# Moving one SiLU ahead of sixteen tap products in ScalarE's order, in a chunked state-space layer

### Which function is being tuned?

```python
# B = 4, S = 1024 steps, D_MODEL = 512, D_INNER = 1024, D_STATE = 16
xr, gate = split(x @ W_in.T, 2)
xr = xr + cond[:, None, :]
xc = silu(causal_depthwise_conv(xr, W_conv) + b_conv)       # 4 taps
xn = (xc - mean(xc)) / sqrt(var(xc) + 1e-5) * ln_g + ln_b
Bm, Cm, dt = split(xn @ W_xproj.T, 3)
dt = tanh(dt @ W_dt.T + b_dt) * 0.01
Ad = 1 - dt * tanh(A_log)
Bd = Bm * minimum(norm(xn), 1)
for t in range(S):
    h = clip(h * Ad[t] + Bd[t] * xn[t], -10, 10)            # h: batch x state x channel
    y[t] = sum_over_state(C[t] * h)
out = x + (y + D * xn) * silu(gate) @ W_out.T
```

### What was edited?

In ScalarE's order for a chunk, the SiLU of the first half of chunk k+3 is issued just ahead of the tap products of its second half. Before, it came after these, the second D products, the middle part of the split inputs and the copy of the output product. No instruction is added or removed, and no other engine's program changes.

```diff
@@ -926,6 +926,7 @@
                 if scan:
                     rows_out(k, 0)
                 if front1:
+                    silu(k + 3, 0, cv)
                     taps_of(k, 1)
                 if front2b:
                     times_d(k, np_, 1)
@@ -933,8 +934,6 @@
                     middle(k)
                 if back:
                     product_out(k - 1, np_)
-                if front1:
-                    silu(k + 3, 0, cv)
                 if front2b:
                     gates(k, 0, np_)
                 if front1:
```

### What does the profiler show before the change?

The page is one execution under the profiler, slowest core; times in us unless marked ns, Lnnn a source line. Parts: engine busy times, 40 slices in busy tenths (PEclk is TensorE's granted clock), DMA queues, the critical chain, the costliest instruction groups (busy, mean ns, idle before and its releaser), DMA issues.

```text
span 1520.3 us, 31050 instructions
## 1 busy us (share of the span) xinstructions
PE 1446.5 (95%) x9824; PEld 878.7 (58%) x9824; DVE 1395.5 (92%) x2540; ACT 970.5 (64%) x2439; POOL 892.4 (59%) x777
## 2 busy tenths in 40 slices
PE   6689999999999999999999999999999999999885
PEld 6665665566666555666655566665556666554331
DVE  4599999999999999999999999999999999999993
ACT  5776666676766667676676766667676676765110
POOL 2156666667666666766666676666667666665111
PEclk8799999999999999999999999999999999999986
DMA  6333332333332233333223333332333333323300
GB/s 211 71 59 72 72 69 67 72 81 66 79 78 68 66 69 80 67 79 80 67 66 68 82 68 76 82 68 66 67 84 66 76 84 68 69 61 75 71 15 21
DMA packets 159936, 110.46 MB, mean 73 GB/s; under 512 B 74864, under 2 KB 142704, under 8 KB 159744
## 3 DMA queue, kind: packets, MB, share of 16 engines
q1 hardware_dynamic: 159872, 109.73, 32.3%
HBM read 32.10 MB, written 8.39 MB: 27 GB/s over the span
## 4 chain that ended last, share of the span: by engine, by line
DVE 73%; PE 15%; issue 8%; ACT 3%; DMA 0%; POOL 0%; POOLq 0%; SPq 0%; DVEq 0%; ACTq 0%
DVE w L1119 38%; DVE g L1124 30%; PE b_bank L375 4%; PE y_ps L415 2%; PE xb L400 2%; PE a_bank L375 2%; ACT taps L716 2%; PE o_ps L438 1%; PE o_ps L452 1%; DVE u L1019 1%; PE a_bank L391 1%; PE o_ps L514 0%; DVE var L989 0%; PE o_ps L431 0%; ACT d_xn L736 0%
## 5 line engine op out<-in xcount | busy, mean ns | idle before, releaser
L1119 DVE SCALAR_TENSOR_TENSOR w<-g,par,xb 128x512 f32<-128x512 f32 x1024 | 765.3, 747 | 36.5 <-PE xb L400 0.5
L1124 DVE TENSOR_SCALAR g<-w 128x512 f32<-128x512 f32 x1024 | 551.5, 539 | 25.8
L415 PE MATMUL y_ps<-g,cw 128*32 128x512 f32 x2048 | 278.0, 615 | 5.3 <-DVE g L1124 5.1
L438 PE MATMUL o_ps<-w_out_s,yg 128*128 128x512 f32 x512 | 276.6, 636 | 3.4 <-POOL yg L1157 3.4
L375 PEld LDWEIGHTS b_bank<-x_t,w_in_s 128*128 128x128 f32 x1920 | 236.7, 193 | 71.0 <-issue 70.8
L716 ACT ACTIVATE taps<-b_bank,vec_s 128x128 f32<-128x128 f32 x960 | 253.3, 412 | 34.3 <-PE b_bank L375 34.3
L234 POOL TENSOR_TENSOR cv<-taps 128x512 f32<-128x512 f32 x61 | 73.5, 1205 | 339.2 <-ACT xc L709 278.6
L375 PE MATMUL b_bank<-x_t,w_in_s 128*128 128x128 f32 x1920 | 261.6, 283 | 0.0
L400 PE MATMUL xb<-xs,uw 64*128 64x512 bf16 x1024 | 225.1, 436 | 21.1 <-DVE w L1119 20.8
L400 PEld LDWEIGHTS xb<-xs,uw 64*128 64x128 bf16 x1024 | 73.1, 139 | 213.7 <-DVE w L1119 102.0
L237 POOL TENSOR_TENSOR cv<-cv,taps 128x512 f32<-128x512 f32 x122 | 153.2, 1256 | 9.6
(11 more groups left out here) (117 smaller groups left out, 1700.2 us busy)
## 6 DMA issues: line engine op xcount, KB each, us to landing
xs<-parts SPq DMA_DIRECT2D x512, 128.0 KB
x_in<-x_d SPq DMA_DIRECT2D x32, 256.0 KB
x_gin<-x_d SPq DMA_DIRECT2D x32, 256.0 KB
uw<-u_turned SPq DMA_DIRECT2D x512, 4.0 KB
x_res<-x_d SPq DMA_DIRECT2D x32, 256.0 KB
out_d<-o_sb SPq DMA_DIRECT2D x32, 256.0 KB
w_in_s<-w_in_d SPq DMA_DIRECT2D x4, 512.0 KB, 7.5
w_in_s<-w_in_d SPq DMA_DIRECT2D x1, 2048.0 KB, 15.6
```

The lines of the kernel that those rows point to most:

```text
L415: mm = pe.matmul(y_ps[32 * c:32 * c + 32, :], cw[grp][:, 32 * s:32 * s + 32], g[:, t % RING, :], start=(r == 0), stop=(r == 3), tile_posit ...
L438: mm = pe.matmul(o_ps[:, :], yg[:, B * jh:B * jh + B, :], w_out_s[:, jh, :], start=(jh == 0), stop=(jh == NT - 1))
L1119: dve.scalar_tensor_tensor(out=w[:, :], in0=g[:, (t - 1) % RING, :], scalar=par[kp][:, 0, t:t + 1], in1=xb[t % XB][:, :], op0=ALU.mult, op ...
L1124: dve.tensor_scalar(g[:, t % RING, :], w[:, :], LIM, -LIM, ALU.min, ALU.max).then_inc(clipped, 1)
```

### How fast was the old version?

| | before |
|---|---|
| median of the runs | 1522.62 us |
| lowest and highest | 1520.76, 1523.3 us |
| the profiled execution's own time | 1522.12 us |
| its span in the profile | 1520.3 us |
| TensorE matmul busy | 1446.5 us (95%) |
| VectorE busy | 1395.5 us (92%) |
| ScalarE busy | 970.5 us (64%) |
| GpSimd busy | 892.4 us (59%) |
| chain that ended last | DVE 73%, PE 15%, issue 8%, ACT 3% |

### What was predicted before the run?

VectorE's recurrence, 32 dependent steps a chunk, sets the end. D products 1.25 us late, less 0.26 us margin, cost about 1.0 us in each of 29 chunks: 29 us, no refund, giving 1551 us, range 1536 to 1560.

### Faster or slower?

The kernel now needs 2.2% more time.

The change made the kernel 2.2% slower: 1555.41 us (1554.61 to 1556.15) against 1521.84 us of before beside it, a ratio of 1.0219 with a 95% interval of 1.0206 to 1.0232.

A forecast was written before the change was run, and what follows sets the result against it.

The forecast's parts named there:

- The slip on ScalarE: ScalarE, second half's taps and D products: moved SiLU and table load end near 733.56, so they slip 1.2 to 1.4 us.
- The stall a chunk: VectorE's recurrence at step 26's broadcast pair: loses 1.25 us of delay less 0.26 us of margin, about 1.0 us.
- The count: VectorE's recurrence: the loss of about 1.0 us comes in each of 29 chunks, 29 us.
- few more: TensorE's later broadcast pairs: where they stay late, a few more us are lost.
- No refund: ScalarE's removed work and GpSimd's second convolution, some 4 us sooner, give nothing back; VectorE has no other wait to shorten.
- contention with GpSimd: VectorE's clips: where GpSimd works while VectorE is stopped, a few us of slowed clips may come back.
- The rival that put the time at 1518 us: VectorE's clips slowed less, or more room on TensorE: nothing stalls, about 1518 us; chances 0.06 faster, 0.08 no change.

### Why was the prediction right, and where its steps were off?

The prediction said that the kernel would be slower, at 1551 us in a range of 1536 to 1560. It measured 1555.41 us. VectorE's recurrence goes through 32 steps in each chunk of time, and TensorE fills the banks that it reads, a pair of steps at a time.

**The main cause.** The SiLU and its table load, put ahead of the second half's tap products, made ScalarE finish the second D products later. TensorE's gate product needs the bank that these free, and the broadcast pair for step 26 of the recurrence stands behind the gate product. VectorE, which had waited 0.5 us in the whole kernel for these pairs, waits 33.2 us after the change, and the span grew by 32.6 us. Five useless copies of 2.55 us in place of the SiLU, with the SiLU left where it was, gave as large a loss (1559.45 us, 38.6 us over before). The moved SiLU with the D products ahead of the taps gave nearly all of it back (1522.52 us).

**The slip on ScalarE was right, if a little large.** The prediction laid 1.28 us of table load and 1.14 us of SiLU against 1.05 us of idle time, put the slip of taps and D products at 1.2 to 1.4 us, and reckoned on with 1.25 us. Measured from the copy of `y_row`, the taps began at 1.64 us before the change (732.19 less 730.55) and at 2.83 us after it (750.86 less 748.03): a slip of 1.19 us. The D products slipped by 1.15 us (from 5.65 to 6.80 us), and the gate product by as much (from 737.51 less 730.55, 6.96 us, to 756.14 less 748.03, 8.11 us).

**The stall a chunk was right, but by two small misses that cancel.** Before, the pair for step 26 was finished, by its modelled end, 0.26 us before its use. The prediction took that off a delay of 1.25 us and got about 1.0 us a chunk. The delay measured 1.15 us, and of the margin only about 0.15 us was there to use: after the change the pair ends at 757.66 and the recurrence, which waits for it, starts at 757.77, so 0.11 us of the 0.26 us goes to the hand-over. Measured from the copy of `y_row`, step 26 began 0.99 us later than before (8.75 to 9.74 us); the 1.04 us of idle time in the view holds a gap of 0.04 us that was there before too. The copies of 2.55 us say the same: there the D products slipped by 1.31 us and step 26 by 1.16 us.

**The count was nearly right.** The prediction took 29 chunks. The trace has the stall in 28, the first chunk being free of it, and in some it is longer, up to 1.17 us: 30.2 us in all, against 29 us predicted. The "few more" that the prediction left open, for pairs of TensorE that stay late, came to 12 further waits of 3.0 us together. They are not at steps 28 and 30, the next pairs, but 11 of them at step 8 of a chunk. In the case looked at, the one 19 us behind the stall, TensorE had worked without a gap since the gate product.

**No refund was right, and for the reason given.** What the change frees on ScalarE lies in front of a wait for TensorE, which took 4.25 us in the chunk after, against 1.79 us before. The convolution starts 4.1 us sooner (7.18 us behind the copy of `y_row`, against 11.24 us), and it serves nothing that the recurrence waits for. With the SiLU placed just behind the D products, ahead of the copies that follow them, the convolution started 1.7 us sooner and the kernel took 1520.96 us against 1520.89 us.

**What was left open, contention with GpSimd, came to nearly nothing in the sum.** The clips lost 7.4 us (551.5 to 544.1), as the prediction allowed. It did not see that another instruction would pay: the one-column product that makes `shift` went from 5.8 to 15.5 us, 9.7 us more. The waits and these two make up the time: the idle time in front of the recurrence's first instruction grew by 31.1 us and VectorE's busy time by 1.7 us, against a span that grew by 32.6 us. The rival that put the time at 1518 us, by lighter clips or by more room on TensorE, had the first half of its mechanism, but 7.4 us of it against 33 us of waits.

**What was not separated.** How the slip would look without the table load was not tried; the load and the SiLU were moved, or stood in for, together. Nor was the full 4.1 us advance of the convolution tried without the slip; that it costs nothing is argued from the account above and from the run with 1.7 us. What holds TensorE's pairs back at step 8 in some chunks and not in others was not followed up.

### What carries over to other kernels?

An engine that is 64% busy can still hold the path: ask of every instruction pushed later not only what reads its result, but which bank or buffer it frees, which in-order engine waits for that, and what stands behind the waiter in that engine's program. The loss is then the time that is pushed ahead (here 2.4 us), less the idle time in front of it (1.05 us), less the margin of the item that waits behind, times the number of chunks. Of a margin read from a trace with modelled ends, only a part may be there: here 0.15 us of 0.26 us. Where the order of the engine that waits is changed instead, follow all the items behind: with the broadcast pair for step 26 put ahead of the gate product, its stall went away, but two of 0.42 and 0.26 us came at steps 28 and 30, and the kernel still took 1546.87 us. A table load travels with the function that needs it, so a moved SiLU of 1.14 us pushed like one of 2.4 us.

### What did the runs show of the hardware?

The product that makes `shift`, on one column, took 0.15 us in 22 chunks after the change and 1.23 us in the other 10. The timelines of GpSimd and of VectorE after the change show one of the long ones:

```profile
687.30 1.37 POOL L1156 TENSOR_TENSOR yg<-y_sum,gate 128x512 f32<-128x512 f32 x1
...
687.45 1.23 DVE L998 TENSOR_TENSOR shift<-raw,rstd 128x1 f32<-128x1 f32 x1
```

The GpSimd product began at 687.30, the VectorE product of two SBUF inputs at 687.45, and the second ended at 688.68, with the first (687.30 + 1.37 = 688.67). All ten long ones began 0.13 to 0.17 us after such a product. The Trainium skill has this under "SBUF — State Buffer", section "SBUF: two separate sides": the port pair that VectorE and GpSimd share is an exclusive lock, which the one that starts first keeps for its whole instruction. On VectorE's side it names instructions with two SBUF inputs, against a GpSimd instruction that reads SBUF, and those in a 2-port mode. This trace agrees for `shift`. For the clips, which have one SBUF input, it agrees in part. After the change, the 328 clips that overlap no GpSimd instruction took 0.43 us each. Of the 696 that overlap one, 19 took 1.29 to 1.53 us, all begun within 0.3 us after its start, but 197 took less than 0.47 us and 290 took 0.52 to 0.62 us, far less than a whole 1.3 us instruction. Where the page says that the loser waits a full instruction, the measurement decides: mostly 0.2 us a clip or less, and sometimes the whole.

The table load took 1.28 us, and the SiLU started 0.02 us after its end (748.64 + 1.28 = 749.92, then 749.94). The Trainium skill, in "ScalarE: Activation LUTs", section "What ACT_TABLE_LOAD costs", states about 1283 ns for the load and 1380 ns more for a drain. The load agrees; no such drain is seen here, neither behind the load nor ahead of it, where the copy had ended at 748.63. Here the measured 1.28 us decides.
